# Node sums turned inside the next dense group, and node updates ahead of the next tables, in three graph-convolution passes

## The chip, the cores and the metric

One core of a Trainium2 chip runs the whole program. The metric is the device time of one execution in microseconds (us), and less is better. TensorE (PE) multiplies matrices, VectorE (DVE) and ScalarE (ACT) do elementwise work and move results out of PSUM, GpSimd (POOL) issues indirect DMAs, and SyncE (SP) issues plain DMAs.

## The reference, cut to what matters

A graph of 12,500 nodes and 212,500 edges (sorted by their target `dst`) goes through three linear message layers and then two layers of a second kind. Only the three first layers are touched here:

```python
def conv(h, W, b):
    m = jnp.concatenate([h[dst], h[src], edge_attr], axis=1) @ W + b
    return jax.ops.segment_sum(m, dst, num_segments=n_nodes)
h = jax.nn.relu(conv(x, W1, b1))
h = jax.nn.relu(conv(h, W2, b2))
return conv(h, W3, b3)
```

Since the message is linear, a layer is: for each node the sum of `h[src]` over its edges, the sum of its edge attributes and its degree, and then one small product per node.

## The kernel before, in words

`conv_pass` runs once per layer (passes 0, 1 and 2). A pass is a loop of `KT` = 38 turns. A turn takes four groups of 11 blocks of 128 edges, at positions 0 to 3, of kinds E, P, E, P (`KINDS`), and the two kinds are summed in different ways.

- **P groups (positions 1 and 3)** are gathered. POOL issues 11 indirect DMAs of table rows (`data`), and PE multiplies them with one-hot matrices `hot` into `p_part`, indexed by place in a window of 128 nodes (`by_window`). ACT copies that out to `by_place` (`copy_places`), PE turns it so that features lie on partitions, into `p_node` (`turn`, in `by_feature`: 3 products, 6 passes on PE), and DVE adds it to the accumulator `acc` (`finish`). The gather for the next turn may start as soon as `by_window` has read the old rows (`s_part`).
- **E groups (positions 0 and 2)** are dense. PE multiplies the whole table `hs`, which stays in SBUF, with a matrix `adj` of edge counts, 98 products into `p_z` (`dense`). ACT copies `p_z` to `zs`, PE spreads it over the window (`scatter`, at the following P position), and DVE adds it (`finish_dense`).
- **Pass 0** has to make the count matrices as well. DVE builds one-hot tables (`pair`), PE multiplies them into `p_count` and `p_end`, ACT and DVE copy those to `adj`, and SP stores each finished `adj` in HBM (`keep`, 3136 KB). Products of the group being built and of the group before it (dense group i = 0 to 10, each some nine products) alternate on PE. In this pass each group, E or P, also has edge attributes. SP loads them (`load_ea`), DVE splits them in three parts and builds `hot` (`prepare_hot`), and they too are summed by place, turned and added.
- **Passes 1 and 2** load the stored matrices back (`bring`), alternating between two buffers, and have `hot`, `turn` and `finish` at the P positions alone.
- **Node updates.** After the last P group of a turn, `finished_quads` looks in a table (`quads`) how many blocks of 512 nodes are complete, mostly none or one, 25 in a pass. For each, PE runs `convolve` (turn the own rows, multiply the sums, multiply the own rows), ACT runs `stage`, DVE runs `rows`, and SP runs `store`. Those engines execute the update in the middle of their own order of the turn.

Each engine follows the order written in its block. Semaphores tie the engines together. All operands of SP's queue go in program order: at position 3 `load_ea` or nothing, then `store`, then `keep`; at the next position 0 the following `load_ea` or `bring`.

The names for the order on PE are `turn(k, pos)`, `by_window`, `dense`, `scatter` and `finished_quads`, and those on DVE are `prepare_hot`, `finish_dense`, `nodes` and `finish`. The accumulator window of `turn` shares the bank `p_node` with `scatter` and with the last product of `convolve`.

## Time and profile before

| | |
|---|---|
| time, median of 3 runs | 12741.37 us (12704.17 to 12759.53) |
| profiled execution, its own time | 12716.19 us |
| its span, first to last instruction | 12714.1 us |
| pass 0, pass 1, pass 2, about | 2575, 1640, 1670 us |
| everything after them (not touched) | about 6600 us |
| busy share of the span | PE 64%, LDWEIGHTS 52%, POOL 47%, DVE 36%, ACT 19% |

The span is that of one execution with the profiler on. The busy shares are means over stages that have different limits, so the rows below look into single turns. In a timeline row the first number is the start in us from the span's start, the second the time from the first to the last instruction of the merged row, and in brackets stands the idle time of the engine before it and what ended it.

### The profile page before, as it was taken

How to read it: one execution, taken by the hardware profiler on the slowest of the kernel's cores; microseconds unless marked ns; L12 is line 12 of the kernel's file. 1: busy time of each engine (PE TensorE's matmuls, PEld its weight loads, DVE VectorE, ACT ScalarE, POOL GpSimd, SP SyncE). 2: the span in 40 equal slices, each digit the busy share in tenths (PEclk: the TensorE clock that was granted, in tenths of full speed). 3: DMA queues.
4: the chain of work that ended last, by engine and by line, in shares of the span. 5: the costliest groups of instructions: out<-in, count | busy, mean ns of one | idle time of the engine just before them, and what ended most of it. 6: DMA issues, size and time to landing. Idle time of an engine off the chain costs nothing. (4 is left out here: it accounts for less than half of the span.)

```text
span 12714.1 us, 174211 instructions
## 1 busy us (share of the span) xinstructions
PE 8123.9 (64%) x56184; PEld 6636.8 (52%) x56185; DVE 4626.7 (36%) x5869; ACT 2407.0 (19%) x3986; POOL 5945.8 (47%) x6001
## 2 busy tenths in 40 slices
PE   3666666667777767777556555665665556556566
PEld 2554555546666656666455454555534455545552
DVE  4444444431111111111244343444563344434448
ACT  2333434320000000000111111111231111111113
POOL 2333333335555455555355555555435555555542
PEclk9777777777777777778677777777777777777777
DMA  4333333344544454445411111111231111111113
GB/s 122 114 114 125 114 115 124 125 135 168 183 179 172 160 187 169 179 169 188 88 44 42 44 42 41 44 44 41 56 88 40 41 42 44 45 42 44 43 47 93
DMA packets 565783, 1238.67 MB, mean 97 GB/s; under 512 B 311858, under 2 KB 391833, under 8 KB 536267
## 3 DMA queue, kind: packets, MB, share of 16 engines
q1 hardware_dynamic: 376260, 1000.71, 21.9%
q0 software_dynamic: 187232, 233.06, 9.3%
q10 hardware_dynamic: 2216, 3.99, 0.1%
q8 instruction: 36, 0.59, 0.0%
q14 instruction: 39, 0.32, 0.0%
HBM read 955.22 MB, written 282.08 MB: 97 GB/s over the span
## 5 line engine op out<-in xcount | busy, mean ns | idle before, releaser
L1660 POOL DMA_INDIRECT data<-q_rows,idx x3328 | 3139.4, 943 | 2680.5 <-ACT idx L1747 1693.0
L843 POOL DMA_INDIRECT data<-h_parts,idx x2508 | 2606.7, 1039 | 3445.9 <-PE p_part L858 2460.6
L964 PE MATMUL p_z<-hs,adj 128*128 128x192 bf16 x22638 | 2541.6, 272 | 604.9 <-issue 559.5
L964 PEld LDWEIGHTS p_z<-hs,adj 128*128 128x128 bf16 x22638 | 2194.4, 109 | 1101.4 <-issue 925.0
L1808 DVE TENSOR_TENSOR_SCAN run<-reset,run,p_turn 128x1024 f32<-128x1024 bf16 x416 | 976.4, 2347 | 2515.7 <-remote 2135.4
L1680 PE MATMUL p_back<-ident,run 128*128 128x128 f32 x3344 | 589.5, 335 | 1413.4 <-DVE run L1808 1187.2
L1686 PE MATMUL part<-hot,t 128*128 128x128 f32 x6688 | 1099.9, 334 | 488.1 <-issue 488.1
L1680 PEld LDWEIGHTS p_back<-ident,run 128*128 128x128 f32 x3344 | 484.0, 174 | 1767.9 <-issue 1766.7
L1686 PEld LDWEIGHTS part<-hot,t 128*128 128x128 f32 x6688 | 1051.0, 247 | 529.7 <-issue 529.7
L1133 DVE TENSOR_TENSOR hot<-ramp,place 128x1408 bf16<-128x1408 f16 x310 | 502.5, 1622 | 2264.7 <-PE p_part L858 2264.7
L1752 ACT COPY back<-p_back 128x1024 f32<-128x1024 f32 x418 | 423.0, 1012 | 4749.8 <-DMA kept_w<-w_beta 2569.7
L1691 PE MATMUL part<-hot,back 128*128 128x128 f32 x6688 | 955.2, 294 | 385.1 <-issue 210.3
L1691 PEld LDWEIGHTS part<-hot,back 128*128 128x128 f32 x6688 | 874.2, 207 | 425.4 <-issue 424.5
L1057 ACT CAST adj<-p_count 128x1012 bf16<-128x1012 f32 x836 | 914.1, 1099 | 809.5 <-PE p_count L953 772.2
L542 DVE TENSOR_TENSOR hot<-p_ramp,ends 128x2048 f32<-128x2048 f32 x416 | 950.1, 2284 | 0.2
L953 PE MATMUL p_count<-high_hot,low_hot 128*128 128x506 f16 x1672 | 608.2, 452 | 0.0
L1071 ACT COPY zs<-p_z 128x192 f32<-128x192 f32 x231 | 73.9, 320 | 2793.6 <-PE p_z L964 2793.6
L1672 PE MATMUL p_feat<-w_edge_feat,feat 128*128 128x512 f32 x832 | 516.0, 697 | 104.6 <-issue 87.9
L1207 DVE TENSOR_SCALAR high_hot<-iota,code 128x1078 f16<-128x1078 f16 x838 | 407.5, 502 | 365.0 <-PE p_count L953 361.0
L1727 PE MATMUL p_turn<-ident,t 128*128 128x128 f32 x3328 | 490.9, 297 | 0.0
L871 PE MATMUL p_node<-ident,by_place 128*64 128x128 f32 x1368 | 283.4, 365 | 286.1 <-issue 196.1
L950 PE MATMUL p_end<-high_hot,low_hot 128*128 128x66 f16 x836 | 174.7, 209 | 429.4 <-DVE high_hot L1207 239.9
(298 smaller groups left out, 7198.7 us busy)
## 6 DMA issues: line engine op xcount, KB each, us to landing
adj<-counted SPq DMA_DIRECT2D x152, 3136.0 KB
counted<-adj SPq DMA_DIRECT2D x76, 3136.0 KB
reset<-flags SPq DMA_DIRECT2D x208, 512.0 KB
data<-q_rows,idx POOLq DMA_INDIRECT x3328
data<-h_parts,idx POOLq DMA_INDIRECT x2508
feat<-in_ea_blocks SPq DMA_DIRECT2D x208, 128.0 KB
ea<-in_ea_cols SPq DMA_DIRECT2D x154, 88.0 KB
rden<-node_rows SPq DMA_DIRECT2D x50, 256.0 KB
```

Of the source, the lines that this page charges most:

```text
L542: return v.tensor_tensor(hot.rearrange("p t j n -> p (t j) n"), chip.p_ramp[:, :].unsqueeze(1).broadcast_to([P, 2 * G, P]), places.unsquee ...
L843: pool.indirect_dma_start(out=data[:, p, j, 0:PARTS], out_offset=None, in_=table[:, :], in_offset=bass.IndirectOffsetOnAxis(ap=idx[:, p, j ...
L953: mm = pe.matmul(p_count[:, m % 2, a, 0:BANK], low_hot[:, q % 2, i, :], high_hot[:, m % 2, a * BANK:(a + 1) * BANK], start=True, stop=True)
L964: mm = pe.matmul(p_z[:, 0:PARTS], adj[:, (q + 1) % 2, hi, :], hs[:, hi, :], start=(hi == 0), stop=(hi == BLOCKS - 1))
L1057: nc.scalar.copy(to, p_count[:, m % 2, :, 0:BANK].rearrange("p a (h w) -> p a h w", w=WIN))\
L1133: return v.tensor_tensor(hot[:, n % 2], chip.ramp16[:, :].unsqueeze(1).broadcast_to([P, GC, P]), places.unsqueeze(2).broadcast_to([P, GC, ...
L1660: pool.indirect_dma_start(out=data[:, r, j, :], out_offset=None, in_=q_rows[:, :], in_offset=bass.IndirectOffsetOnAxis(ap=idx[:, r, j:j + ...
L1672: pe.matmul(p_feat[:, r % 2, :], feat[:, r, :], w.edge[:, :, :].rearrange("p j f -> p (j f)"), start=True, stop=True).then_inc(s_feat, 1)
L1680: b = pe.transpose(p_back[:, j * P:(j + 1) * P], run[:, par, j * P:(j + 1) * P], chip.ident[:, :])
L1686: pe.matmul(part[:, x, 0, :], t3[:, slot, j, 1:3, :].rearrange("p b f -> p (b f)"), hot[:, par, 0, j, :], start=(j == 0), stop=(j == G - 1))
L1691: m = pe.matmul(part[:, x, 1, :], back[:, j, :], hot[:, par, 1, j, :], start=(j == 0), stop=(j == G - 1))
L1808: v.tensor_tensor_scan(run[:, r % 2, :], reset[:, r, :], p_turn[:, :], run[:, (r + 1) % 2, GE - 1:GE], ALU.add, ALU.max).then_inc(s_run, 1)
```

## The change

Four edits, all in `conv_pass`. No instruction is added or removed apart from a few register and semaphore operations; DMAs stay on their queues in the same order, but their waits can be met at other times.

1. In `dense`, `between` becomes a table from i to a function. PE no longer turns a P group's sums before the next dense group. It does so inside it, after i = 0 in pass 0 and after i = 1 in passes 1 and 2. In pass 0 the turn of the E group's own attribute sums moves from after i = 1 to after i = 3.
2. At position 3 PE turns that P group's sums ahead of the node update, not behind it, and the update then waits until they are added.
3. At position 3 DVE does `finish_dense`, `finish`, `nodes` and only then `prepare_hot`. At position 1 it does `finish_dense` ahead of `prepare_hot`.
4. At position 2 (and in pass 0 for the E group's own sums too) DVE adds the sums later: behind `prepare_hot` and `pair` 2, and behind `pair` 5 in place of 3.

```diff
-                pe.wait_ge(s_nodes, k + (1 + (pos >= POS_P[-1])))
+                pe.wait_ge(s_nodes, k + 1)
...
-                    if between and i == 1:
-                        between()
+                    if i in between:
+                        between[i]()
...
                         def banks_read():
-                            pe.wait_ge(s_by_place, k * H + (nth[pos] + 2))
-                            pe.wait_ge(s_dense_added, k * NQ + (NQ + 1))
+                            pe.wait_ge(s_added, k * H + (nth[pos] + 2))
                             gate(pe)
 
                         if pos == POS_P[-1]:
+                            turn(k, pos)
                             finished_quads(chip, pe, k - 1, convolve, banks_read)
-                            turn(k, pos)
                     else:
-                        if pos - 1 in POS_P:
-                            turn(k, pos - 1)
                         if first:
                             by_window(k, pos, None)
-                        dense(k, POS_E.index(pos), between=(lambda pos=pos: turn(k, pos)) if first else None)
+                        between = {}
+                        if pos - 1 in POS_P:
+                            between[0 if first else 1] = lambda pos=pos: turn(k, pos - 1)
+                        if first:
+                            between[3] = lambda pos=pos: turn(k, pos)
+                        dense(k, POS_E.index(pos), between=between)
...
-                        prepare_hot(k, nth[pos] + 2)
                         for q in done_with(pos):
                             finish_dense(k, q, k * H + (nth[pos] + 1))
                         if pos == POS_P[-1]:
+                            finish(k, pos)
                             nodes(k)
-                            finish(k, pos)
+                        prepare_hot(k, nth[pos] + 2)
                     else:
                         q = POS_E.index(pos)
-                        if pos - 1 in POS_P:
-                            finish(k, pos - 1)
                         if first:
                             prepare_hot(k, nth[pos] + 2)
                             for i in range(2, GC):
                                 pair(k, q, i)
-                                if i == 3:
+                                if i == 2 and pos - 1 in POS_P:
+                                    finish(k, pos - 1)
+                                if i == 5:
                                     finish(k, pos)
                                     place_slots(k, q)
...
                         else:
                             place_slots(k, q)
+                            if pos - 1 in POS_P:
+                                finish(k, pos - 1)
```

**Place 1, PE in passes 1 and 2, positions 1 and 2.** The first row is `by_window`, the row of `to_window,zs` is `scatter`, the row of `ident,by_place` is `turn`, the rows of `hs,adj` are the dense group. Before:

```order
L858 MATMUL p_part<-data,hot 128x192 x11
L974 REGISTER_ALU
L978 MATMUL p_node<-to_window,zs 64x128 x3
L922 REGISTER_ALU
L871 MATMUL p_node<-ident,by_place 64x128 x3
L964 MATMUL p_z<-hs,adj 128x192 x98
```

and in the changed kernel, where the turn stands behind the first 17 of the 98 products:

```order
L857 MATMUL p_part<-data,hot 128x192 x11
L973 REGISTER_ALU
L977 MATMUL p_node<-to_window,zs 64x128 x3
L963 MATMUL p_z<-hs,adj 128x192 x17
L921 REGISTER_ALU
L870 MATMUL p_node<-ident,by_place 64x128 x3
L963 MATMUL p_z<-hs,adj 128x192 x81
```

**Place 2, the end of a turn in passes 1 and 2 (position 3).** On PE before, the last product of `convolve` (`wa,h_t`), the branches around the update, the turn, and the end of the loop's body:

```order
L1000 MATMUL p_node<-wa,h_t 128x64 x4
L1002 REGISTER_ALU
L585 REGISTER_ALU
L585 COMPARE_AND_BRANCH
L582 UNCONDITIONAL_BRANCH
L925 REGISTER_ALU
L871 MATMUL p_node<-ident,by_place 64x128 x3
L1011 REGISTER_ALU
L1011 COMPARE_AND_BRANCH
```

In the changed kernel, the turn follows `scatter`, and the loads of the `quads` table and the branch over the update come behind it:

```order
L977 MATMUL p_node<-to_window,zs 64x128 x3
L870 MATMUL p_node<-ident,by_place 64x128 x3
L580 ISA
L580 TENSOR_LOAD quads
L580 ISA x3
L580 TENSOR_LOAD quads
L580 ISA x2
L582 COMPARE_AND_BRANCH
```

On DVE at the same place before, `prepare_hot` (`hot<-`) and then `finish_dense` (`acc<-acc,p_node`), with the node update behind it:

```order
L1133 TENSOR_TENSOR hot<-ramp_2,place 128x1408
L1224 ISA
L1224 TENSOR_LOAD eregs
L1224 ISA x2
L1229 ISA
L1229 TENSOR_TENSOR acc<-acc,p_node 64x128
L580 REGISTER_ALU
```

In the changed kernel `finish_dense` and `finish` stand there together, and `prepare_hot` has gone behind the update:

```order
L1225 TENSOR_LOAD eregs
L1225 ISA x2
L1230 ISA
L1230 TENSOR_TENSOR acc<-acc,p_node 64x128
L1173 ISA
L1173 TENSOR_LOAD cregs
L1173 ISA x2
L1179 ISA
L1179 TENSOR_TENSOR acc<-acc,p_node 64x128
L580 REGISTER_ALU
```

**Place 3, PE in pass 0, position 0.** `p_end` and `p_count` count edges, `p_z` is a dense step, and `by_place 49x128` is the turn of the E group's own sums. Before, i = 1, the turn and i = 2:

```order
L953 MATMUL p_count<-high_hot,low_hot 128x506 x2
L964 MATMUL p_z<-hs,adj 128x192 x9
L922 REGISTER_ALU
L924 ISA
L925 REGISTER_ALU
L866 MATMUL p_node<-ident,by_place 49x128
L942 REGISTER_ALU
L950 MATMUL p_end<-high_hot,low_hot 128x66
```

In the changed kernel the same turn stands between i = 3 and i = 4, two steps later:

```order
L952 MATMUL p_count<-high_hot,low_hot 128x506 x2
L963 MATMUL p_z<-hs,adj 128x192 x9
L921 REGISTER_ALU
L923 ISA
L924 REGISTER_ALU
L865 MATMUL p_node<-ident,by_place 49x128
L941 REGISTER_ALU
L949 MATMUL p_end<-high_hot,low_hot 128x66
```

## Rows read from the trace of the kernel before

**Rows 1.** The page's head.

```profile
span 12714.1 us, 174211 instructions
```

**Rows 2.** Busy time by stage: pass 0, pass 1, pass 2 (columns: PE, PEld, DVE, ACT, POOL).

```profile
135.00:2710.00 2575.00, 1719.16 (x13480) 1306.98 (x13480) 1179.63 (x2395) 1013.32 (x1210) 894.43 (x836) 0.78 0.34 117
2760.00:4400.00 1640.00, 1183.66 (x9767) 1031.37 (x9768) 239.32 (x484) 93.63 (x296) 848.36 (x828) 0.78 0.50 178
4440.00:6110.00 1670.00, 1205.06 (x9956) 1047.27 (x9956) 221.36 (x434) 94.38 (x302) 855.62 (x836) 0.79 0.50 176
```

**Rows 3.** Timeline of pass 0, an E group that follows no node update.

```profile
2067.58 2.45 SPq L770 DMA_DIRECT2D ea<-in_ea_cols  x2
...
2077.73 0.34 DVE L1144 CAST dense_ea<-ea 128x176 bf16<-128x176 f32 x1 [4.40 <-DMA ea<-in_ea_cols]
...
2080.64 0.91 DVE L1207 TENSOR_SCALAR high_hot<-iota,code 128x1078 f16<-128x1078 f16 x2
...
2081.29 0.21 PE L950 MATMUL p_end<-high_hot,low_hot 128*128 128x66 f16 x1 [3.50 <-issue]
```

**Rows 4.** Waits of pass 0 from 400 to 2700 us: total, times, longest.

```profile
DVE dense_ea L1144 <- DMA ea<-in_ea_cols: 297.6, 41, 13.1
```

**Rows 5.** Groups by line: the turns of the E groups' own sums (pass 0).

```profile
L866 PE MATMUL p_node<-ident,by_place 128*49 128x128 f32 x152 | 32.1, 294 | 9.4 <-DVE acc L1320 9.4
```

**Rows 6.** Timeline of pass 0, around the end of a node update.

```profile
2036.74 0.06 DVE L1300 MEMSET scratch<- 1x1 f32 x1
...
2036.92 0.94 POOL L843 DMA_INDIRECT data<-h_parts,idx  x1 [0.30 <-issue]
...
2040.80 1.64 SPq L770 DMA_DIRECT2D ea<-in_ea_cols  x2
...
2049.41 0.34 DVE L1144 CAST dense_ea<-ea 128x176 bf16<-128x176 f32 x1 [9.58 <-DMA ea<-in_ea_cols]
```

**Rows 7.** Timeline of pass 1, two dense groups that follow no update.

```profile
3547.55 1.22 PE L871 MATMUL p_node<-ident,by_place 128*64 128x128 f32 x6 [2.20 <-DVE scratch L1300]
3548.70 6.94 PE L964 MATMUL p_z<-hs,adj 128*128 128x192 bf16 x67
...
3558.70 0.94 POOL L843 DMA_INDIRECT data<-h_parts,idx  x1 [0.31 <-issue]
...
3561.57 3.20 PE L964 MATMUL p_z<-hs,adj 128*128 128x192 bf16 x19 [1.64 <-issue]
...
3568.03 0.84 PE L871 MATMUL p_node<-ident,by_place 128*64 128x128 f32 x6 [1.41 <-issue]
...
3579.99 0.94 POOL L843 DMA_INDIRECT data<-h_parts,idx  x1 [0.30 <-issue]
...
3582.85 0.96 PE L964 MATMUL p_z<-hs,adj 128*128 128x192 bf16 x5 [1.08 <-issue]
```

**Rows 8.** Timeline of pass 1, a node update and the dense groups behind it.

```profile
3587.87 1.78 PE L987 MATMUL p_z<-identb,hs 128*64 128x128 bf16 x12 [0.83 <-issue]
...
3598.31 10.26 PE L964 MATMUL p_z<-hs,adj 128*128 128x192 bf16 x98
...
3599.72 0.94 POOL L843 DMA_INDIRECT data<-h_parts,idx  x1 [0.30 <-issue]
...
3602.76 0.33 SPq L793 DMA_DIRECT2D adj<-counted  x1
...
3613.06 6.82 PE L964 MATMUL p_z<-hs,adj 128*128 128x192 bf16 x78 [0.54 <-DMA adj<-counted]
```

**Rows 9.** Timeline of pass 2, a dense group that starts early behind an update.

```profile
5329.44 4.62 PE L964 MATMUL p_z<-hs,adj 128*128 128x192 bf16 x33
...
5334.15 0.94 POOL L843 DMA_INDIRECT data<-h_parts,idx  x1 [0.30 <-issue]
...
5337.07 6.62 PE L964 MATMUL p_z<-hs,adj 128*128 128x192 bf16 x62 [0.43 <-issue]
```

**Rows 10.** DMA issues: the stores of node updates in passes 0 and 1 together.

```profile
h_parts<-out SPq DMA_DIRECT2D x50, 192.0 KB
```

More of the change, by code:

```diff
@@ L936, in by_window, with dense @@
                 products(pos, slot).then_inc(s_part, 1)
-            def dense(k, q, count=True, between=None):
+            def dense(k, q, count=True, between={}):
                 for i in range(GC):
```

## The prediction, made before the changed kernel ran

> **What bounds the kernel now.** I first read where the time lies: the three passes take some 5,900 us of a span of 12714.1 us, the rest is untouched [rows 1, 2]. In none of the passes is PE or any other engine busy throughout (PE about 70%), so the order of waits decides. So the next views are timelines of single groups, and in each I ask what ends last before the next `by_window`.
>
> In pass 0 it is a load. SP issues the edge attributes just behind the 3136 KB store of counts, at 2067.58; DVE can split them only at 2077.73; then follow the split, `hot` and the one-hot table of i = 2 (2080.64), and PE resumes at 2081.29 [rows 3]. The wait for that load makes 297.6 us in 41 of the groups between 400 and 2700 us [rows 4]. All that PE does ahead of i = 2 lies in its shadow. Behind a node update it is the same chain, only SP comes to it later: update done 2036.74, load issued 2040.80, landed 2049.41 [rows 6]. There the last gather issue stands at 2036.92, a point to keep in mind.
>
> In passes 1 and 2 the reader should look at where the dense group pauses. PE runs 67 of 98 products without a break, then only a few at a time, with idle time that no semaphore explains ("issue"), and runs freely again at 3561.57. POOL's last gather issue was at 3558.70, that is 2.87 us before. In the next group the two are 3579.99 and 3582.85, 2.86 apart [rows 7]; in pass 2 5334.15 and 5337.07, 2.92 apart [rows 9]. SP behaves alike: its load of counts goes out at 3602.76, 3.04 us after the last gather issue at 3599.72, although nothing it waits for in the program is still open [rows 8]. My reading: while POOL issues a gather, the other sequencers get their next instructions slowly, and what PE has in stock lasts about 90 products. That the supply of instructions is the cause is inferred; that the end of the pause keeps its distance to the gather is read. And the gather starts when the `by_window` before has ended, wherever the turn stands. So such a group lasts: `by_window`, the gather (11 issues), 2.9 us, and the products still left, 19 in 3.20 us in the one, 5 in 0.96 us in the other [rows 7].
>
> **Pass 0.** The turns of P sums, `finish`, and `finish_dense` move about inside the shadow of the load: nothing gained or lost. If the cover went (a load that landed 4 us earlier), the waits taken out would be worth up to 3.5 us a group [rows 3]. The turn of the E group's own sums leaves the shadow: behind i = 3 it stands on PE's path between the late table and the end of the group. These turns take 32.1 us in 76 groups (x152 passes), 0.42 us each with both passes, mostly at the lower clock where they stand now [rows 5]. Some now fall after the clock has risen, so I take 0.3 us: 76 x 0.3 = **+23 us** (bounds 0 and 32). DVE's `finish` behind `pair` 2 and `pair` 5 has slack, since PE needs over 1 us for a step and DVE half of that; cover gone, it costs 0.3 us each. `prepare_hot` behind the update, some 3 us, is covered by the 9.58 us that DVE waits for the load [rows 6]. The update may start earlier by the 3 us of `prepare_hot` and later by turn and `finish`, so about 0.5 us earlier; but the store's and the load's issue are tied to the gather (2040.80 is 3.9 us behind its last issue), so I book nothing.
>
> **Passes 1 and 2, turns without an update** (38 less 25 [rows 10], in two passes: 26). Position 0: PE waited 2.20 us for DVE's `nodes` before the turn; now only `finish_dense` is in front, but the table loads and the branch over the update come behind the turn, ahead of the dense group. Bounds 0 and 2.20, I take the middle, 1.1 us. Position 2: the wait of 1.41 us goes, since the turn comes 17 products later [rows 7]. Neither reaches the end in full, because PE then reaches its pause earlier and the pause ends when it did. In the pause it completed 98 - 67 - 19 = 12 products in 5.9 us, 2 per us. So 1.1 us earlier means 2 products fewer behind it, at 3.20 / 19 = 0.17 us: 0.4 us. At position 2, 1.41 x 2 = 3 of the 5 products, 0.5 us. Sum 0.9 us a turn, 26 x 0.9 = **-24 us**. Bounds: nothing, and the whole 1.1 + 1.4 = 2.5 us a turn, -65 us.
>
> **Turns with an update** (2 x 25 = 50). `convolve` started at 3587.87, once `finish_dense` was through. Now turn (0.84 to 1.22 us) and `finish` come first, with only `hot` taken out of the way, so it starts 1 to 2 us later; the dense group, no longer behind `rows` and the turn, starts 2 to 3 us earlier than 3598.31 [rows 7, 8]. What that is worth is shown by rows 9, where the group started early by chance: PE paused at 33 to 36 products until the gather was through, and the other 62 took 6.62 us. In rows 8 about as many were left at 3602.6 and took 3598.31 + 10.26 - 3602.6 = 6.0 us. So 0.65 us lost, nothing won: an idle PE comes back at the lower clock. The next group waits for its counts until 3613.06, 0.54 us; a later start uses that up. Its turn of 0.84 us now stands inside it: 0.84 x 2 x 0.17 = 0.3 us. Sum 0.65 - 0.54 + 0.3 = 0.4 us, x 50 = **+20 us**. Bounds: four more products done in the pause, -0.7 us (-35 us), and twice the loss of clock, +1.3 us (+65 us).
>
> **Sum.** +23 - 24 + 20 = +19 us. The profiled execution took 12716.19 us (2.1 us outside its span), 25 us less than the median of 12741.37; the sum is made on the former and carried to the latter: 12741 + 19 = **12760 us**. A measurement can tell about 0.5%, 64 us, from no change.
>
> **Rivals.**
>
> *The waits come back (faster).* The distance of 2.9 us would then be a chance and PE's pause would move forward with its start. For it: the rows show no semaphore that ties PE to the gather. Against it: the same distance in both passes and on SP too. Its time: 26 x 2.5 = 65 us, and for the updates, where the counts' landing at 3613.06 keeps the turn from shrinking by more than about 1.3 us, 50 x 1.3 = 65 us; with +23 that is -107 us, 12634 us. The Trainium skill (Runtime: NRT & Kernel Launch, "Instruction fetch mechanics") says that sequencers fetch ahead on their own and that this is mostly hidden; by that rule this rival holds. The pauses on "issue" speak against it here. Chance 0.2.
>
> *SP's load goes late (slower).* `convolve` starts 1 to 2 us later, so `store` does, and `bring` is queued behind it on SP. At present the gather hides that, since SP gets to the load 3.0 us after its last issue anyway [rows 8]. From the point where `store` is so late that the load goes out later than that, each us is a us of the next dense group. With 1.5 us: 50 x 1.5 = 75, and +19: 12835 us. The same page says that a taken branch out of the fetched window forces a fetch; SP takes several between store and load, which would make this worse, and no row shows one alone. Chance 0.2.
>
> *Nothing of the kind matters.* All edits lie in shadows; 12741 us. It is inside my main case.
>
> **Chances and range.** Main case 0.6, with its own range 12700 to 12800 (its terms' bounds do not all fall on one side). The others 0.2 each. Some of the main case's upper end lies beyond 12805, so: faster 0.2, same 0.57, slower 0.23. The range of 12650 to 12835 us leaves out about a tenth on either side.
>
> **What the profile after would show.** Right: in passes 1 and 2 no wait between `scatter` and the dense group, a longer pause on "issue", and its end again 2.9 us after the last gather issue; update turns as long as before; pass 0 longer by 20 us at an unchanged wait for the attribute load. Wrong: a pause that ends earlier, SP's loads of counts that go out at another distance from the gather, dense groups of pass 0 that start before the load lands.

## The result and the profile after

The changed kernel took 12803.23 us, median of 29 runs (12729.22 to 12863.08), and the kernel before, on the same chip, 12731.9 us, median of 29 (12664.52 to 12796.82). The ratio is 1.0053, 95% interval [1.0038, 1.0068], that is 48 to 87 us more. I had said 12760 us, 19 us more. The sign and the range held. The size did not: 19 us were forecast and about 70 measured. That it came out even this near is luck, for the terms below hold two large errors of opposite sign.

The busy time by stage, pass 0, 1 and 2, in the columns of [rows 2], whose last three are granted clock, DMA share and GB/s:

```profile
135.00:2875.00 2740.00, 1684.98 (x13648) 1258.49 (x13648) 1189.08 (x2434) 1012.29 (x1220) 897.00 (x838) 0.77 0.32 111
2900.00:4510.00 1610.00, 1151.24 (x9944) 1027.33 (x9944) 234.00 (x482) 93.57 (x299) 818.98 (x814) 0.78 0.50 178
4560.00:6163.00 1603.00, 1163.74 (x9944) 1030.98 (x9944) 203.30 (x412) 93.27 (x299) 819.04 (x814) 0.79 0.50 177
```

From the first to the last product of the dense groups, pass 0 now lasts 2699.5 us (before 2575.7, so +124), pass 1 1602.1 us (1636.3, -34) and pass 2 1596.8 us (1631.2, -34). The granted clock is much the same in all three, so this is no matter of clock. The part behind the passes, which the change does not touch, was 38 us longer in this profile; over all kernels profiled on this chip it lies between 6609 and 6648 us without any order in it, and I count it as scatter. That leaves +56 us by the profile (one execution of each kernel), beside +67 by the ratio.

**Pass 0.** I cut each pass into sections, from one `by_window` of a P group to the next. Sections without an update went from 28.74 to 29.31 us (means of 52), those with one from 44.63 to 48.80 us (means of 23). That is 52 x 0.57 = 30 us and 23 x 4.17 = 96 us, together the pass's 124 us within 2 us. Three quarters of the loss lie in the updates. The timeline of such a section in the changed kernel (start, length, engine, line, operation, number; in brackets the idle time before it and what ended it):

```profile
2326.19 1.32 PE L857 MATMUL p_part<-data,hot 128*128 128x242 bf16 x11
...
2334.62 1.94 PE L999 MATMUL p_node<-wa,h_t 64*128 64x64 f32 x8 [0.98 <-issue]
...
2337.51 0.38 ACT L1094 COPY part_s<-p_part 128x260 f32<-128x260 f32 x1 [3.03 <-remote]
...
2338.93 0.62 PE L857 MATMUL p_part<-dense_ea,hot 128*128 128x49 bf16 x11 [2.37 <-issue]
...
2340.93 0.94 POOL L842 DMA_INDIRECT data<-h_parts,idx  x1 [0.30 <-issue]
...
2343.94 0.42 DVE L1273 TENSOR_TENSOR conv<-p_node,part_s 128x256 f32<-128x256 f32 x1 [13.72 <-remote]
2344.18 0.20 ACT L1067 COPY by_place<-p_part 128x49 f32<-128x49 f32 x1 [6.30 <-DMA counts_e<-kept_turns]
2344.36 1.91 ACT L1058 CAST adj<-p_count 128x1012 bf16<-128x1012 f32 x2
...
2349.54 1.65 SPq L770 DMA_DIRECT2D ea<-in_ea_cols  x2
...
2358.14 0.34 DVE L1145 CAST dense_ea<-ea 128x176 bf16<-128x176 f32 x1 [8.15 <-DMA ea<-in_ea_cols]
```

The reader should follow one value. PE's last product of the update (L999) is over at 2336.56, and DVE needs nothing else, for `part_s` is there at 2337.89. Yet DVE starts its first operation of the update at 2343.94, after 13.72 us of idle time that "remote" ended: the signal came 7.4 us late. DVE was not late itself: its sequencer had passed the wait before this one at 2338.00, and the trace has the change of the semaphore at 2343.91. PE had gone on to the next `by_window` and the count products of two steps. Their signals are late too and all arrive at once, with their semaphores' changes at 2344.03 and 2344.08: ACT's copies of `by_place` and `adj`, which wait for these products, start at 2344.18 and 2344.36. (The end of a product is modelled in a trace. Outside the gathers it can be trusted for this: in pass 0 of the kernel before, the semaphore changes within 0.02 us of it for all 832 products that can be matched.) What does stand nearby is the gather's last issue, at 2340.93, 3.0 us before DVE's start. Then all is late in a row. The attribute load goes out at 2349.54, 23.4 us behind the start of the `by_window` (2326.19), where [rows 6] had it at 2040.80, 19.2 us behind its own (2021.57, below), and DVE splits it after the same 8.6 us. The waits from 400 to 2700 us (total, times, longest), beside [rows 4], show the new one next to the old:

```profile
DVE dense_ea L1145 <- DMA ea<-in_ea_cols: 357.8, 58, 8.2
DVE conv L1273 <- remote: 287.7, 21, 13.8
```

In the kernel before the same step stood in the same gather, and this signal was hardly late:

```profile
2021.57 1.32 PE L858 MATMUL p_part<-data,hot 128*128 128x242 bf16 x11
...
2031.04 1.97 PE L1000 MATMUL p_node<-wa,h_t 64*128 64x64 f32 x8
...
2033.66 0.43 DVE L1272 TENSOR_TENSOR conv<-p_node,part_s 128x256 f32<-128x256 f32 x1 [6.61 <-PE p_node L1000]
```

DVE starts 0.65 us behind PE's end, 3.3 us ahead of the gather's last issue at 2036.92 [rows 6]. Over the 23 updates of these sections it is 0.6 to 2.2 us before and 7.3 to 8.4 us now. Late signals as such are not new. Of the products that end during a gather of pass 0 (turns left out, as their signals can't be matched surely), 54 of 382 had signals more than 1 us late before, up to 4.3 us, and 206 of 479 now. Outside the gathers there is none in either kernel. What is new is that a signal is hit on which the update and the load hang.

**Passes 1 and 2.** The update shows the same there:

```profile
3381.25 1.07 PE L857 MATMUL p_part<-data,hot 128*128 128x192 bf16 x11
...
3389.49 1.94 PE L999 MATMUL p_node<-wa,h_t 64*128 64x64 f32 x8 [0.95 <-issue]
...
3395.57 0.94 POOL L842 DMA_INDIRECT data<-h_parts,idx  x1 [0.30 <-issue]
3396.50 9.63 PE L963 MATMUL p_z<-hs,adj 128*128 128x192 bf16 x98 [5.07 <-issue]
3398.78 0.42 DVE L1273 TENSOR_TENSOR conv<-p_node,part_s 128x256 f32<-128x256 f32 x1 [13.78 <-remote]
...
3403.57 3.12 SPq L793 DMA_DIRECT2D adj<-counted  x2
...
3414.27 2.08 PE L963 MATMUL p_z<-hs,adj 128*128 128x192 bf16 x12 [6.44 <-DMA adj<-counted]
```

DVE starts 3.2 us behind the last gather issue, SP's load goes out 22.3 us behind the `by_window` instead of 19.2, and the next dense group waits 6.44 us for it where [rows 8] had 0.54. Against that stands a dense group as before has none, here at position 0 with no update ahead of it:

```profile
3431.11 8.25 PE L963 MATMUL p_z<-hs,adj 128*128 128x192 bf16 x98 [1.57 <-issue]
...
3441.80 0.94 POOL L842 DMA_INDIRECT data<-h_parts,idx  x1 [0.30 <-issue]
3444.30 0.32 ACT L1072 COPY zs<-p_z 128x192 f32<-128x192 f32 x1 [16.60 <-remote]
```

It runs its 98 products in 8.25 us without the pause of [rows 7], in the middle of the gather. Its result is held up too: ACT's copy of it starts 5 us late, at 3444.30, 2.5 us behind the last issue at 3441.80. But that is earlier than a group with a pause was through, 3.8 and 6.1 us behind the last issue in [rows 7]. Of the 58 dense groups in sections that neither have an update nor follow one, none took less than 14.7 us before; now 27 take less than 10.3 us, the turn in them included. Means over both passes: those sections fell from 20.4 to 17.0 us (29 in each pass, -196 us in all), those with an update rose from 24.4 to 26.8 us (23 in each, +112), those behind one from 19.9 to 20.3 us (+17). The sum is -67 us, as the passes' lengths say.

### The profile page after: what moved, and what is told of

Read it like the earlier page. It is cut to its first block and busy times, and to the rows that moved or that the text cites. A ratio compares the mean times of both kernels' runs of the same rounds, so it can differ in the third digit from the quotient of the medians.

```text
span 12807.3 us, 174074 instructions
## 1 busy us (share of the span) xinstructions
PE 7982.2 (62%) x56184; PEld 6534.7 (51%) x56185; DVE 4619.1 (36%) x5869; ACT 2400.0 (19%) x3986; POOL 5916.3 (46%) x6001
## 5 line engine op out<-in xcount | busy, mean ns | idle before, releaser
L842 POOL DMA_INDIRECT data<-h_parts,idx x2508 | 2576.2, 1027 | 3531.6 <-PE p_part L857 2450.4
L963 PE MATMUL p_z<-hs,adj 128*128 128x192 bf16 x22638 | 2462.3, 271 | 708.7 <-issue 449.1
L1230 DVE TENSOR_TENSOR acc<-acc,p_node 64x128 f32 x231 | 64.1, 277 | 1652.8 <-PE p_node L977 1652.8
L949 PEld LDWEIGHTS p_end<-high_hot,low_hot 128*128 128x128 f16 x836 | 88.6, 106 | 913.5 <-issue 912.5
```

The source lines that it names most:

```text
L842: pool.indirect_dma_start(out=data[:, p, j, 0:PARTS], out_offset=None, in_=table[:, :], in_offset=bass.IndirectOffsetOnAxis(ap=idx[:, p, j ...
L963: mm = pe.matmul(p_z[:, 0:PARTS], adj[:, (q + 1) % 2, hi, :], hs[:, hi, :], start=(hi == 0), stop=(hi == BLOCKS - 1))
```

## The experiments

The experiments ran on three chips, on which the kernel before took 12730, 13040 and 12965 us. I call them the first, second and third chip, take the first comparison (12732 us) as of the first, and compare lengths within one of them. The kernel before was profiled on the first alone. The table has what each experiment showed (lengths of the passes from the first to the last dense product; sections of pass 0 without and with an update, mean). The two kernels with six issues have a time in us in place of a ratio. The means of the kernel before and of those two are over all sections; the others leave out the last few of the pass, which changes them by 0.15 us at most.

| kernel, chip | ratio to before | pass 0 | pass 1 | pass 2 | without | with |
|---|---|---|---|---|---|---|
| before, 1 | 1 | 2575.7 | 1636.3 | 1631.2 | 28.74 | 44.63 |
| changed, 1 | 1.0053 | 2699.5 | 1602.1 | 1596.8 | 29.34 | 48.80 |
| inside only, 1 | 0.9973 | 2612.0 | 1614.8 | 1603.6 | 29.40 | 44.75 |
| update only, 1 | 0.9993 | 2658.6 | 1577.1 | 1590.8 | 28.74 | 48.52 |
| turn behind, 1 | 0.9924 | 2625.4 | 1589.7 | 1549.7 | 29.51 | 45.01 |
| changed with a stop, 1 | 1.0113 | 2698.2 | 1656.6 | 1615.9 | 29.19 | 49.01 |
| before, 6 issues, 2 | 12075.64 us | 2496.6 | 1249.6 | 1207.1 | 27.83 | 43.20 |
| changed, 6 issues, 2 | 12030.43 us | 2543.6 | 1228.5 | 1152.9 | 29.26 | 42.18 |
| own turn at i = 3 alone, 2 | 1.0024 | 2659.6 | 1653.6 | 1661.4 | 29.74 | 45.89 |
| combined, 2 | 1.0021 | 2606.6 | 1693.5 | 1668.1 | 29.23 | 45.02 |
| changed, 3 | 1.0081 | 2698.7 | 1687.7 | 1622.4 | 28.89 | 49.89 |
| changed, padded, 3 | 1.0077 | 2695.9 | 1687.8 | 1613.2 | 28.89 | 49.87 |
| turn behind, 3 | 1.0056 | 2640.7 | 1694.5 | 1660.5 | 29.65 | 45.41 |
| combined, 3 | 1.0015 | 2596.7 | 1693.2 | 1660.5 | 29.03 | 45.01 |

Each edit below is against the kernel named, cut to what matters, with conditions left out that are the same in all passes.

**1. Only the turns inside the dense groups** (against before).

```diff
+                        between = {}
                         if pos - 1 in POS_P:
-                            turn(k, pos - 1)
+                            between[0 if first else 1] = lambda pos=pos: turn(k, pos - 1)
...
+                            between[1] = lambda pos=pos: turn(k, pos)
+                        dense(k, POS_E.index(pos), between=between)
```

DVE's `finish` of the P sums moves with the turn, as in the change.

> Kernel: of the change only its inside part. The turn of the P group's sums at position 1 goes inside the next dense group (behind the first product row in pass 0, behind i = 1 in passes 1 and 2), finish behind pair 2 or behind place_slots; the E group's own turn stays behind i = 1 and the order around the update stays as before. Stretches are taken from the first to the last product of the dense groups in a pass: before 2575.7, 1636.3 and 1631.2 us, changed kernel 2699.5, 1602.1 and 1596.8 us. Theory A (the update is what costs: PE runs on behind it and its signals arrive late): pass 0 within 10 us of before, passes 1 and 2 shorter than before by 10 to 50 us each, total ratio 0.992 to 0.999. Theory B (the turns inside the dense group cost, because they stand on PE's path in pass 0): pass 0 longer by 40 us or more, total ratio above 1.002.

12691.68 us, ratio 0.9973 [0.9953, 0.9992]. This part is a gain, and the update's sections stay at 44.75 us: theory B, that the inside turns are what costs in the update, falls. Pass 0 was 36 us longer, more than the 10 us that theory A allowed, nearly all of it in sections without an update (29.40 us against 28.74). Part of that is the experiment's own: with `finish` of the P sums behind `pair` 2, E's own turn at i = 1 has to wait for it. In the groups by line its idle time rises from 9.4 us ([rows 5]) to 288.9:

```profile
L866 PE MATMUL p_node<-ident,by_place 128*49 128x128 f32 x144 | 38.2, 358 | 288.9 <-issue 255.8 <-DVE acc L1183 23.8 <-DVE acc L1325 9.4
```

Most of it lies in the shadow of the attribute load; the start of i = 2 moved from +15.65 to +16.18 us.

**2. Only the order around the update** (against before).

```diff
                         if pos == POS_P[-1]:
+                            turn(k, pos)
                             finished_quads(chip, pe, k - 1, convolve, banks_read)
-                            turn(k, pos)
...
-                        prepare_hot(k, nth[pos] + 2)
                         for q in done_with(pos):
                             finish_dense(k, q, k * H + (nth[pos] + 1))
                         if pos == POS_P[-1]:
+                            finish(k, pos)
                             nodes(k)
-                            finish(k, pos)
+                        prepare_hot(k, nth[pos] + 2)
```

PE's waits ahead of the update and of the next `by_window` change as in the change.

> Kernel: of the change only its update part. At position 3 turn and finish come ahead of the update, PE's wait for the node updates ahead of the next body is gone, prepare_hot stands behind nodes; all other turns stay where they were before. Theory A (update): pass 0 longer than before by 90 to 115 us (25 updates at some 4.2 us), the update's end some 20 us behind the start of its by_window instead of 15, total ratio 1.005 to 1.010, since passes 1 and 2 get at most little back from this part (0 to -35 us each). Theory B (inside): pass 0 within 20 us of before, ratio within 0.3% of 1.

12720.98 us, ratio 0.9993 [0.9974, 1.0012]. Pass 0 as theory A had it in kind, sections with an update of 48.52 us and +83 us in the pass. But passes 1 and 2 gave back 100 us, where I had allowed 70 at most, so the total did not move and my 1.005 to 1.010 was wrong. Parts 1 and 2 add up in pass 0 (36 + 83 = 119, the whole change +124). In passes 1 and 2 they don't (-49 and -100 alone, -69 together). Both get at the same pause: of the 58 dense groups above, 20 take less than 10.3 us in experiment 1 and 28 in this one, where before it was none.

The view that tells the kernels apart best is one row, the first operation of the update on DVE in pass 0 (from 148 to 2600 us; behind the bar its idle time and what ended it), here of before, of this experiment and of experiment 1:

```profile
L1272 DVE TENSOR_TENSOR conv<-p_node,part_s 128x256 f32<-128x256 f32 x22 | 9.3, 425 | 153.7 <-PE p_node L1000 129.5 <-remote 24.2
```

```profile
L1283 DVE TENSOR_TENSOR conv<-p_node,part_s 128x256 f32<-128x256 f32 x21 | 8.9, 424 | 288.0 <-remote 288.0
```

```profile
L1277 DVE TENSOR_TENSOR conv<-p_node,part_s 128x256 f32<-128x256 f32 x21 | 8.9, 424 | 149.4 <-PE p_node L1000 117.2 <-remote 32.2
```

A signal that comes at once is put down to PE's product; one that comes late is "remote". So it is 7.0 us a time before and 13.7 with the new order.

**3. All of the change but the turn, which stands behind the update again** (against the changed kernel).

```diff
                         if pos == POS_P[-1]:
-                            turn(k, pos)
                             finished_quads(chip, pe, k - 1, convolve, banks_read)
+                            turn(k, pos)
...
                         if pos == POS_P[-1]:
-                            finish(k, pos)
                             nodes(k)
+                            finish(k, pos)
```

PE's two waits go back with it, so PE again waits for the node updates ahead of this turn.

> Kernel: the changed kernel with one part undone: the turn and finish of position 3 stand behind the update again, with the wait for the nodes that this turn has; the turns inside the dense groups, finish_dense ahead of prepare_hot, and prepare_hot behind nodes all stay as changed. Theory A1 (PE that runs on into the next body while the update is open makes the signals late): DVE's first addition of the update follows PE's product by about 1 us as before (lateness of the product's signal was 7.4 us in the changed kernel), pass 0 at 2575 to 2610 us, ratio 0.993 to 1.000. Theory A2 (VectorE's order, prepare_hot behind nodes, makes the update late): pass 0 stays near 2690 us, ratio about 1.005.

12637.55 us, ratio 0.9924 [0.9902, 0.9945], on this chip the fastest of all: undoing this move, with PE's waits, is worth 1.3%. VectorE's new order alone (theory A2, pass 0 near 2690 us) is therefore not what makes the loss. But theory A1 does not come out as written either: pass 0 is 2625.4 us and not 2575 to 2610, and the signal is still 3.2 to 5.0 us late and not 1.

```profile
L1277 DVE TENSOR_TENSOR conv<-p_node,part_s 128x256 f32<-128x256 f32 x21 | 8.9, 424 | 200.3 <-remote 162.3 <-issue 38.0
```

That is 9.5 us a time. It costs little because `convolve` starts earlier (3.3 us behind the `by_window`; before 5.8, changed 4.7), so that the signal is through 2.0 to 2.8 us ahead of the gather's last issue. Sections with an update are at 45.01 us.

**4. The changed kernel, with PE stopped until the node updates are through.**

```diff
                             finished_quads(chip, pe, k - 1, convolve, banks_read)
+                            pe.wait_ge(s_nodes, k + 2)
+                            gate(pe)
```

> Kernel: the changed kernel with one wait more: behind the update PE waits for the node updates (s_nodes at k + 2) before it goes on to the next by_window, as it did in the kernel before; turn and finish stay ahead of the update. Theory A1 (PE running on makes the signals late): the late signals go, update ends 4 to 6 us earlier in pass 0, pass 0 shorter than the 2699.5 us of the changed kernel by 60 to 110 us; in passes 1 and 2 PE loses its early start (+0 to +40 us each). Theory A3 (turn and finish ahead of the update alone make it late, through the gather that runs meanwhile): pass 0 stays at 2690 us or grows.

12859.97 us, ratio 1.0113 [1.0084, 1.0142]; sections with an update 49.01 us. I had favoured the idea that PE, which now runs on into the next body, makes its own signals late. It does not. Here PE stands still behind its product and the signal is as late:

```profile
2115.67 1.93 PE L1000 MATMUL p_node<-wa,h_t 64*128 64x64 f32 x8 [1.03 <-issue]
...
2121.93 0.94 POOL L843 DMA_INDIRECT data<-h_parts,idx  x1 [0.30 <-issue]
...
2124.88 0.42 DVE L1285 TENSOR_TENSOR conv<-p_node,part_s 128x256 f32<-128x256 f32 x1 [13.66 <-remote]
...
2128.49 0.42 SPq L777 DMA_DIRECT2D h_parts<-out  x1
```

PE's product ends at 2117.60 and DVE starts 7.28 us later, 2.95 us behind the last gather issue. Of the theories, A3 is left: the turn and `finish` ahead of the update make it late, through the gather that runs meanwhile. How they do it this does not show.

**5 and 6. The gather cut to six issues**, in the kernel before and in the changed one. Both leave out the rows of five of the eleven gathered groups and use those of the first five twice.

```diff
-                    for j in range(GC):
+                    for j in range(6):
                         pool.indirect_dma_start(
...
-                    pe.wait_ge(s_row[slot], k * (16 * GC) + 16 * GC)
+                    pe.wait_ge(s_row[slot], k * (16 * 6) + 16 * 6)
...
-                return data[:, slot, j, :] if slot is not None else dense_ea[:, j, 0:EA]
+                return data[:, slot, j % 6, :] if slot is not None else dense_ea[:, j, 0:EA]
```

The same wait on ACT is changed alike.

> Kernel: the kernel before, with 6 instead of 11 gather issues in each P group of the aggregation; the products read the rows of the six gathered groups a second time, so PE's work is the same and five of eleven groups' rows are left out. Theory G (PE's pause and late signals are tied to the gather on GpSimd): in passes 1 and 2 the dense group's pause ends some 2.9 us behind the sixth issue, that is about 6.2 us earlier in the section, and the no-update pair of sections, 41 us before, shrinks by 8 to 12 us. Theory P (the pause belongs to PE's instruction stream alone, its length or its place in memory): the pause still stands at about 67 to 79 products and lasts its 5 to 6 us.

> Kernel: the changed kernel, with 6 instead of 11 gather issues in each P group, as in the run beside it. In the changed kernel the signal of the update's last PE product came 7.4 us late in pass 0 and 6.9 us late in passes 1 and 2, each time 2.9 to 3.2 us behind the last gather issue. Theory G: the same distance of 2.9 to 3.2 us to the sixth issue, so the signal is at most 1.5 us late, SP's load in pass 0 goes out at +18 to +19.5 us instead of +23.3, and the section with an update in pass 0 is back at 44 to 45 us instead of 48.8. Theory P: the signal stays some 7 us late and the section at 48 us or more.

One execution each: 12075.64 and 12030.43 us, beside 13040 us for the kernel before on this chip. In the first, a dense group of pass 1:

```profile
3394.14 6.28 PE L964 MATMUL p_z<-hs,adj 128*128 128x192 bf16 x74
...
3399.09 0.94 POOL L843 DMA_INDIRECT data<-h_parts,idx  x1 [0.30 <-issue]
3401.18 2.14 PE L964 MATMUL p_z<-hs,adj 128*128 128x192 bf16 x24 [0.76 <-issue]
```

PE halts at about the same place, behind 74 products ([rows 7] 67), but for 0.76 us instead of about 6, and is free 2.1 us behind the sixth issue. The pair of sections shrinks from 41 us (first chip) to 2 x 13.7 = 27 us, by 14 us where I expected 8 to 12. Theory P, that the pause is of PE's stream alone, falls. In the second, the update of pass 0:

```profile
2011.38 0.95 POOL L843 DMA_INDIRECT data<-h_parts,idx  x1 [0.30 <-issue]
2011.50 1.94 PE L1000 MATMUL p_node<-wa,h_t 64*128 64x64 f32 x8 [1.18 <-issue]
2013.65 0.38 ACT L1104 COPY part_s<-p_part 128x260 f32<-128x260 f32 x1 [2.29 <-remote]
2014.21 0.42 DVE L1283 TENSOR_TENSOR conv<-p_node,part_s 128x256 f32<-128x256 f32 x1 [7.31 <-ACT part_s L1104]
...
2019.82 1.64 SPq L770 DMA_DIRECT2D ea<-in_ea_cols  x2
```

The last issue is over at 2012.33, before PE's product, and that product's signal is on time: the product ends at 2013.44, its semaphore changes at most 0.4 us later, and DVE waits only for `part_s`, which is itself let go 2.3 us behind the last issue. The load goes out at +17.0 us in both kernels, and the section with an update is 42.18 us (I expected 44 to 45), now 1.0 us shorter than in the kernel before (43.20). So around the update the new order is as such no worse, even a little better; there it costs what it costs through the long gather. Pass 0 as a whole is still 47 us longer than in experiment 5, since its sections without an update went from 27.83 to 29.26 us. There the change costs more, not less, when the gather is short; which part of it does was not tried.

One thing the two runs can't part. Fewer issues also mean fewer transfers, and the last packet of a gather ends only some 2.2 us behind the last issue. Whether PE and its signals are held up by GpSimd's issuing or by the transfers themselves was not tested.

**7. Only E's own turn behind i = 3** (against before).

```diff
-                    if between and i == 1:
-                        between()
+                    if between and i == 3:
+                        between()
...
-                                if i == 3:
+                                if i == 5:
                                     finish(k, pos)
                                     place_slots(k, q)
```

> Kernel: of the change only one part: in pass 0 the E group's own turn stands behind i = 3 and finish behind pair 5; all else as before. My prediction put +23 us on this step. The run with the inside part but the own turn at i = 1 already showed sections without an update of 29.40 us where before has 28.74 and the changed kernel 29.34. Theory O (own turn costs, as predicted): section 29.0 to 29.4 us, pass 0 longer by 15 to 32 us. Theory I (the P group's turn inside the dense group costs, the own turn nothing): section 28.6 to 28.9 us, pass 0 within 8 us of 2575.7.

13070.93 us against 13040.19, ratio 1.0024 [1.0013, 1.0034], which is 17 to 44 us. This is the term that I had put at +23. Theory I falls, as far as it says that the own turn costs nothing. By the sections it is more than I expected, 29.74 against 29.23 us in experiment 8 on the same chip, which has the own turn at i = 1.

**8. Combined:** pass 0 with its turns where they were, passes 1 and 2 with the P group's turn inside, the turn of position 3 behind the update; `finish_dense` ahead of `prepare_hot`, and `prepare_hot` behind `nodes` (against the kernel of experiment 3; `finish` goes back with the turns).

```diff
                         if pos - 1 in POS_P:
-                            between[0 if first else 1] = lambda pos=pos: turn(k, pos - 1)
+                            if first:
+                                turn(k, pos - 1)
+                            else:
+                                between[1] = lambda pos=pos: turn(k, pos - 1)
...
-                            between[3] = lambda pos=pos: turn(k, pos)
+                            between[1] = lambda pos=pos: turn(k, pos)
```

> Kernel: the parts that the runs so far favour: pass 0 as before but for finish_dense ahead of prepare_hot and prepare_hot behind nodes; in passes 1 and 2 the P group's turn inside the dense group behind i = 1; turn and finish of position 3 behind the update as before. Expected if the parts add up: pass 0 at 2575 to 2590 us (the version with the turns inside the dense group had 2625), passes 1 and 2 at 1590 and 1550 us as in that version, total ratio 0.987 to 0.991. If the passes' gain is a matter of chance of PE's position in memory and not of these parts, the passes fall anywhere between 1550 and 1636 us and the ratio between 0.991 and 1.001.

13072.82 us, ratio 1.0021 [1.0007, 1.0034], where I expected 0.987 to 0.991. Pass 0 was near what I had hoped, passes 1 and 2 were 104 and 118 us longer than in experiment 3. As the chip was another one, the versions had to be compared once more on one chip.

**9. The changed kernel again** (no edit), **10. the same, padded** (against the changed kernel):

```diff
             if not first:
                 pe.wait_ge(s_hs, 16)
+            for _ in range(37):
+                pe.wait_ge(s_w, 16 * 6)
+                gate(pe)
```

> Kernel: the changed kernel once more. The two batches so far ran on two chips on which the kernel before itself takes 12730 and 13040 us, so versions have to be compared on one chip: this call holds the changed kernel, the same with padding, the version with turn and finish behind the update, and the combined version. Expected: ratio 1.0038 to 1.0068 as in its first measurement if the chip does not matter; if the gather is slower on this chip than on the first, the late signal costs more and the ratio lies above 1.007.

> Kernel: the changed kernel with 74 more instructions (37 waits that are always met, 37 empty ones) in PE's stream ahead of the loop of each pass, so that all of PE's loop code lies at other addresses while its order is the same. Theory G (the order of the work against the gather decides): the signal of the update's last product is 6 to 8 us late as without padding, pass 0 within 20 us of the unpadded kernel of the same call, and the ratio the same within 0.2%. Theory P (the place of PE's code in memory decides, and the change cost time only by shifting it): the lateness is another one, 0 to 5 us, and pass 0 differs by over 40 us.

13061.1 us, 1.0081 [1.006, 1.0101], and 13065.16 us, 1.0077 [1.0056, 1.0099]. I had tied a ratio above 1.007 to a slower gather; but from first to last issue it takes 13.9 us in pass 0 on both chips. The padding changed nothing: DVE's row in pass 0, of experiment 9 and then 10:

```profile
L1283 DVE TENSOR_TENSOR conv<-p_node,part_s 128x256 f32<-128x256 f32 x21 | 8.9, 425 | 292.1 <-remote 292.1
```

```profile
L1286 DVE TENSOR_TENSOR conv<-p_node,part_s 128x256 f32<-128x256 f32 x21 | 8.9, 425 | 291.7 <-remote 291.7
```

So a shift of PE's loops by 74 instructions changes nothing; other shifts were not tried.

**11. Turn behind the update, again** (as 3), **12. combined, again** (as 8).

> Kernel: the changed kernel with turn and finish of position 3 behind the update again, as in the run that gave 0.9924 on the first chip. Expected if that gain is the order's doing on any chip: ratio 0.989 to 0.997 here too. If it hangs on the chip (on the second one the combined version, which has the same passes 1 and 2, lost there what it should have won: 1693.5 and 1668.1 us against 1589.7 and 1549.7 us), ratio 0.998 to 1.004 and passes 1 and 2 above 1640 us on a chip of the second kind.

> Kernel: the combined version (passes 1 and 2 as in the run with turn and finish behind the update, pass 0 with its turns ahead of the dense group as in the kernel before). Expected beside the version with all turns inside on the same chip: passes 1 and 2 equal within 20 us, since there the two kernels have the same instructions; pass 0 shorter by 20 to 40 us if the P group's turn inside the dense group costs 0.66 us in each of the 50 groups without an update. Against before: 0.987 to 0.993 on a chip of the first kind, 1.000 to 1.003 on one of the second.

13039.38 us, 1.0056 [1.004, 1.0072], and 12985.97 us, 1.0015 [1.0004, 1.0026]. Passes 1 and 2 of the two agree within 2 us, and pass 0 of the combined version is 44 us shorter, so keeping both turns of pass 0 where they were is worth 0.4%. The changed kernel's loss in pass 0 is there on this chip too, 49.89 us against 45.41 and 45.01 in a section with an update. But the gain of experiment 3 is not: its passes 1 and 2 take 1694.5 and 1660.5 us here and took 1589.7 and 1549.7 there. What differs can be read in pass 1, experiment 3 on the first chip and 11 on the third (same kernel, columns as above):

```profile
2797.00:4443.00 1646.00, 1102.22 (x10000) 997.93 (x10000) 253.65 (x524) 94.91 (x309) 832.44 (x837) 0.77 0.50 180
```

```profile
2816.00:4568.00 1752.00, 1160.88 (x10000) 1014.11 (x10000) 253.76 (x523) 96.86 (x309) 829.72 (x837) 0.74 0.48 169
```

PE was granted 0.74 of its clock there instead of 0.77 and needed 59 us more for its products. That is part of the 105 us. The other part that the traces show is the late signal again: the update's last product is signalled 5.8 us late in pass 1 on the first chip and 8.6 us late on the third, which over 23 updates is 63 us (the two overlap, so they don't add up to 105). The gather takes the same 13.0 to 13.1 us from first to last issue on both. Why the signal is later on one chip is open. None of the four versions run on the third chip beat the kernel before there.

In the combined version the signal is late in pass 0 as well, 3.8 to 7.3 us, although the turn stands behind the update:

```profile
L1277 DVE TENSOR_TENSOR conv<-p_node,part_s 128x256 f32<-128x256 f32 x22 | 9.3, 424 | 235.8 <-remote 235.8
```

Yet its sections with an update take 45.01 us, because the signal is through 0.4 to 2.6 us ahead of the gather's last issue and not 3 us behind it. So it is not the lateness as such that costs, but where it leaves the end of the update.

## Why the prediction was right and wrong, point by point

**What bounds the kernel: the tie to the gather right, its cause not.** That the end of PE's pause keeps its distance to the gather was a reading of three cases; experiment 5 moved the gather's end by five issues and the end of the pause went with it. The distance itself went from 2.9 to 2.1 us, so it is not quite a constant. What I had not seen is the other half: signals of PE's products are held back by the gather as well, at worst until some 3 us past its last issue, although PE runs on. I called the cause "supply of instructions". The trace of the kernel before speaks against it. It records 91 DMA packets of the kind "instruction", none of them between 224 and 2714 us, nor between 2820 and 4415 us, that is none inside the loops of passes 0 and 1 but for their start. As far as the trace tells, nothing was being fetched in the pauses. And for a signal that comes late while PE goes on working, the cause would have to be another anyway. What it is no run here shows. The Trainium skill (Runtime: NRT & Kernel Launch, "Instruction fetch mechanics") calls the fetching mostly hidden, and this trace does not contradict it: the pauses of 5 to 6 us stand on "issue", but no fetch stands beside them.

**Pass 0, sections without an update: right.** +23 us predicted, all for the own turn behind i = 3. That turn alone measured 17 to 44 us (experiment 7), and the sections without an update of the changed kernel are 30 us longer. That experiment 1, with the own turn still at i = 1, is 36 us longer shows that the P group's turn inside is not free either, and that such costs don't simply add.

**Pass 0, the update: the step that failed.** I wrote that "the store's and the load's issue are tied to the gather" and that I "book nothing". The update is indeed some 1 us earlier on PE (`convolve` starts 4.7 us behind the `by_window`, before 5.8), as I said. But the load stood at +19.2 us because the update ended at +15.2 and SP came 4 us behind, and DVE's part of the update was not tied to the gather before. It became so: its signal waits until 3.0 us past the gather's last issue, the load goes out at +23.4, and that is 4.17 us each, +96 us in the 23 sections. I took one distance of 3.9 us for a tie without asking which event would be late if another signal fell into the gather.

**Passes 1 and 2, turns without an update: mechanism wrong, size wrong.** -24 us predicted, by a pause that starts earlier and ends when it did; -196 us measured, in sections that neither have an update nor follow one. That is three times my bound of -65 us. In part of the dense groups, as in the one of 8.25 us above, the pause does not begin at all. Either of the two parts is enough for that. In each version on the first chip these sections take 16.8 to 18.5 us, where before they take 20.4. The bound was too narrow, since it only let waits shrink that I could see.

**Passes 1 and 2, turns with an update: wrong in size.** +20 us predicted with a bound of +65, 112 + 17 = +129 us measured. This is the effect of my second rival, SP's load gone late, with its price of the right order (I had 1.5 us an update; it is 22.3 us behind the `by_window` instead of 19.2), but more by the late signal (6.9 us) than by a later `convolve` (6.2 and 7.0 us behind the `by_window` in passes 1 and 2, before 4.3 and 4.2). It is also the sign of being wrong that I had named: the load goes out 8.0 us behind the last gather issue in the update shown, and no longer 3.0.

**The sum.** +23 - 24 + 20 = +19 us against +124 - 196 + 129 = +57 by the profile. The two sums are near each other by chance. The first rival, that the waits come back, held for the sections without an update, with three times its 65 us, and failed for the updates, where it wanted another 65.

**What stays open.** Why the same product's signal is nearly on time in one order and late in the other, in the same gather: not PE's running on (4) and not a shift of the code by 74 instructions (10). VectorE's order is cleared of the loss (3), not of every lateness, since the kernels that keep it with the turn behind the update still have 3.2 to 7.3 us in pass 0. And why passes 1 and 2 of one kernel differ by 105 and 111 us from chip to chip: clock and late signal are parts, their cause is not known. The kernel before seems to differ less: its time on the third chip less the 6805 us that the untouched part takes there leaves 6160 us, on the first 12731 less 6609 leaves 6122; for the version of experiment 3 the last dense product stands at 6022 and 6258 us.

## What to carry to other kernels

Where a gather on GpSimd runs beside other work, look at when a product's signal is seen and not only when the product ends: idle time on "remote" behind an engine that has long gone on is a cost that no busy time shows. Before work is moved into such a stretch, find what is signalled there and what hangs on it; here one part of the change alone gave 0.9973 and the other 0.9993, and together they lost, 1.0053: their losses in pass 0 add up (36 and 83 us), their gains in passes 1 and 2 don't. A version should be timed on more than one chip when the gain is under 1%: 0.9924 on one was 1.0056 on another.

## What the runs showed that I had not expected

- In the five runs with the turn ahead of the update, on two chips and with all eleven issues, the signal of the update's last product is let through 2.9 to 3.3 us behind the gather's last issue in pass 0 (a few of experiment 4 at 1.5 to 2.3) and 3.1 to 3.8 us in passes 1 and 2. That is 7.4 us late in pass 0 and 6.9 in passes 1 and 2 (changed kernel). With six issues instead of eleven it is at most 0.4 us late.
- Signals of PE's products are late only during a gather, and in every kernel here: in pass 0 of the kernel before 54 of 382 by more than 1 us, outside its gathers none of 832.
- A dense group of 98 products can run through a gather in 8.25 us without a pause; the pause of 5 to 6 us in the kernel before is not forced by the gather's presence alone. No packet of instructions is on record inside the loops where the pauses are.
- The same kernel's PE was granted 0.77 in pass 1 on one chip and 0.74 on another, and was busy 1102.22 and 1160.88 us for the same 10000 products.
- The untouched part behind the passes takes 6609 to 6648 us on the first chip and 6801 to 6808 us on the third.
